# Token-major base steps, two accumulators for the expert tiles, their scalings on VectorE, and the combination by batches

## What was changed

Expert tiles: even and odd tiles add into two DRAM tensors, each add waiting for the one two tiles before. In the scans beside them, the shift and clamp ahead of an exponential (`lay_shift`) and the lower bound of the denominator go from ScalarE to VectorE. The 32 passes over weights for their mean magnitude are spread over every second tile.

Read-back: the 16 pieces of both tensors go to buffers of their own, TensorE turns and adds each pair in one accumulation with the identity, and additions and `Z` go batch by batch, the last two batches between the shared steps; the first eight ratio rows are loaded ahead.

Base steps: tokens are now on the partitions. 128 row blocks of 128 tokens each fill one of four PSUM banks with gate and up; ScalarE takes the silu of 256 columns, and one VectorE instruction multiplies by the coefficient, a column, and by up. GpSimd's multiplication and the coefficient rows' DMAs are gone. The first basis writes `Ssum`, later ones add to it two row blocks at a time. At the end TensorE turns the sum back, ScalarE and VectorE split it.

```diff
-    acc = dram("acc", [T, D], F32)
+    accs = [dram(f"acc{u}", [T, D], F32) for u in range(2)]
     slots = dram("slots", [E0 * T, 2], F32)
-    ck_rows = dram("ck_rows", [KB, T], F32)
...
-    Ssum = sb("Ssum", [P, 2, T], F32, at=g_at)
+    Ssum = sb("Ssum", [P, T // P, HU], F32, at=g_at)
...
+    sgs = sg + cwb
...
-    back = [sb(f"back{u}", [P, D], F32, at=g_at + u * 2048) for u in range(8)]
+    back = [[sb(f"back{u}_{i}", [P, D], F32, at=both + (u * C + i % 4) * T * 4 + i // 4 * S * 4) for i in range(T // P)] for u in range(2)]
...
-    rl = [ro, num]
+    rl = [sb(f"rl{u}", [P, S], F32, at=nf_at + u * S * 4) for u in range(4)] + [kt, ad, num, ro]
...
-    ABS_AT = {20 + k: (("w1", k) if k < 16 else ("w2", k - 16)) for k in range(32)}
+    ABS_AT = {4 + 2 * k: (("w1", k) if k < 16 else ("w2", k - 16)) for k in range(32)}
...
-                    sp.dma_start(acc.rearrange("(q p) d -> p q d", p=P),
-                                 zero[:, :].rearrange("p (o d) -> p o d", o=1).to_broadcast([P, T // P, D])).then_inc(s_ini, 16)
+                    for acc in accs:
+                        sp.dma_start(acc.rearrange("(q p) d -> p q d", p=P),
+                                     zero[:, :].rearrange("p (o d) -> p o d", o=1).to_broadcast([P, T // P, D])).then_inc(s_ini, 16)
...
+        def load_ratios1(lo, hi):
+            for i in range(lo, hi):
+                b = i // C
+                sp.dma_start(rl[i % 8][:, :], ratios[0, i]).then_inc(s_rld[b % 2], 16)
+
+        sp.wait_ge(s_den, 16 + LAYS_EXP - 1)
+        load_ratios1(0, 4)
...
+        load_ratios1(4, 5)
...
             ratio_store(16 + q, *expert_lay(q))
+        sp.wait_ge(s_bw, 2 * (16 + LAYS_EXP))
+        load_ratios1(5, 7)
         sp.wait_ge(s_rst, 16 * LAYS_EXP)
...
-        def load_ratios1(lo, hi):
-            for i in range(lo, hi):
-                if i >= 2:
-                    sp.wait_ge(s_zm, NB * C + i - 1)
-                sp.dma_start(rl[i % 2][:, :], ratios[0, i]).then_inc(s_rld[i % 2], 16)
-
-        load_ratios1(0, 2)
-        sp.wait_ge(s_sca, 16 * NT0)
+        load_ratios1(7, 8)
+        for u in range(2):
+            sp.wait_ge(s_sca[u], 16 * NT0 // 2)
         for i in range(T // P):
-            if i >= 4:
-                sp.wait_ge(s_trx, TURNED0 + i - 3)
-            sp.dma_start(back[i % 4][:, :], acc[i * P:(i + 1) * P, :]).then_inc(s_wld[i % 4], 16)
-        shared_part(14)
-        load_ratios1(2, 2 * C + 2)
-        shared_part(15)
-        load_ratios1(2 * C + 2, 3 * C + 2)
-        shared_part(16)
+            for u in range(2):
+                sp.dma_start(back[u][i][:, :], accs[u][i * P:(i + 1) * P, :]).then_inc(s_wld[i // Q], 16)
+            if i == 7:
+                shared_part(14)
         sp.wait_ge(s_ab, 32)
         mx_load(k)
-        load_ratios1(3 * C + 2, NB * C)
-        shared_part(17)
+        shared_part(15)
+        for b in (2, 3):
+            sp.wait_ge(s_zm, NB * C + C * (b - 1))
+            load_ratios1(b * C, (b + 1) * C)
+            shared_part(14 + b)
...
-        def cw_load(s):
-            n, tt = NK + s, s % 4
-            sp.wait_ge(s_g, 2 * n - 2 * CW_SLOTS + 2)
-            sp.dma_start(cwb[s % CW_SLOTS][:, :], ck_rows[s // 4:s // 4 + 1, tt * S:(tt + 1) * S].to_broadcast([P, S])).then_inc(s_cwb[s % CW_SLOTS], 16)
...
-        for b in range(NB):
-            sp.wait_ge(s_rev[3], b + 1)
-            sp.dma_start(ck_rows[:, b * S:(b + 1) * S], ckT[:, :]).then_inc(s_cst, 16)
-        sp.wait_ge(s_cst, 16 * NB)
-        cw_load(0)
+        sp.wait_ge(s_rev[3], NB)
...
-            if s + 1 < 4 * KB:
-                cw_load(s + 1)
...
+    def lay_shift(v, s, l, i, buf):
+
+        v.wait_ge(s_den, s)
+        v.tensor_scalar(euk[:, :], buf[:, :], ub[:, l, i:i + 1], 30.0, ALU.add, ALU.min).then_inc(s_uk, 1)
...
-    def lay_den(v, s, dst, d_out=df):
+    def lay_den(v, s, dst, d_out=df, guarded=False):
 
         v.wait_ge(s_bw, 2 * s + 2)
-        v.tensor_tensor(dst[:, :], euk[:, :], d_out[:, S - 1:2 * S - 1], ALU.add).then_inc(s_den, 1)
+        if guarded:
+            mine(v, v.tensor_tensor(dst[:, :], euk[:, :], d_out[:, S - 1:2 * S - 1], ALU.add))
+            v.tensor_scalar(dst[:, :], dst[:, :], 1e-8, None, ALU.max).then_inc(s_den, 1)
+        else:
+            v.tensor_tensor(dst[:, :], euk[:, :], d_out[:, S - 1:2 * S - 1], ALU.add).then_inc(s_den, 1)
...
-        def gate(n, m, scale, ready):
-            if ready is not None:
-                v.wait_ge(s_scw, ready)
-                v.tensor_tensor(sg[m][:, :], sg[m][:, :], hbk[m][1][:, :], ALU.mult).then_inc(s_g, 1)
-            else:
-                v.wait_ge(s_silu, 2 * n + m + 1)
-                v.scalar_tensor_tensor(sg[m][:, :], sg[m][:, :], scale, hbk[m][1][:, :], ALU.mult, ALU.mult).then_inc(s_g, 1)
+        def gate(n, m, scale):
+            v.wait_ge(s_silu, 2 * n + m + 1)
+            v.scalar_tensor_tensor(sg[m][:, :], sg[m][:, :], scale, hbk[m][1][:, :], ALU.mult, ALU.mult).then_inc(s_g, 1)
...
-                lay_den(v, s - 1, dens[q % 2], dfs[q % 2])
+                lay_den(v, s - 1, dens[q % 2], dfs[q % 2], True)
+            if lay and not odd:
+                v.wait_ge(s_ktl[m % 2], 48 * (m // 2 + 1))
+                lay_shift(v, s, l, i, (kt, kt_b)[m % 2])
...
         def z_batch(b):
+            v.wait_ge(s_rld[b % 2], 64 * (b // 2 + 1))
             for i in range(b * C, (b + 1) * C):
-                v.wait_ge(s_rld[i % 2], 16 * (i // 2 + 1))
                 v.wait_ge(s_zs, i + 1)
                 z = zs[i % C][:, :]
-                v.tensor_tensor(z, z, rl[i % 2][:, :], ALU.mult).then_inc(s_zm, 1)
+                v.tensor_tensor(z, z, rl[i % 8][:, :], ALU.mult).then_inc(s_zm, 1)
 
         add_back(0)
+        z_batch(0)
         add_back(1)
-        z_batch(0)
-        add_back(2)
         z_batch(1)
-        add_back(3)
         v.wait_ge(s_wsg, 1)
...
@@ -1532,6 +1537,7 @@
         for n in range(N0, N0 + 4):
             shared_step(n, 1.0, n == N0, lambda k: k + 32, wt)
             if n < N0 + 2:
+                add_back(n - N0 + 2)
                 z_batch(n - N0 + 2)
...
-        mine(v, v.memset(Ssum[:, :, :], 0.0))
-
-        def base_half(n, m, s):
-            gate(n, m, None, 2 * s + m + 1)
-            v.wait_ge(s_g, 2 * n + m + 1)
-            st = Ssum[:, m, (s % 4) * S:(s % 4 + 1) * S]
-            v.tensor_tensor(st, st, sg[m][:, :], ALU.add).then_inc(s_sadd, 1)
+        v.wait_ge(s_rev[3], NB)
+
+        def base_pair(j):
+            u, i = j // (T // P // 2), 2 * j % (T // P)
+            g = sgs[j % 4]
+            for h in range(2):
+                half_ = slice(h * HU, (h + 1) * HU)
+                v.wait_ge(s_bs, 2 * j + h + 1)
+                v.scalar_tensor_tensor(g[:, half_] if u else Ssum[:, i + h, :], g[:, half_], ck[:, i + h, u:u + 1],
+                                       quad[(2 * j + h) % 4][:, HU:2 * HU], ALU.mult, ALU.mult).then_inc(s_bg, 1)
+            if u:
+                v.wait_ge(s_bg, 2 * j + 2)
+                at_least(v, s_ba, j - 2 * KB + 1)
+                st = Ssum[:, i:i + 2, :].rearrange("p i k -> p (i k)")
+                v.tensor_tensor(st, st, g[:, :], ALU.add).then_inc(s_ba, 1)
...
-            base_half(n, 0, s)
+            base_pair(2 * s)
             ternary(s, 32 + done, done, 0 if s < 16 else 1)
             done += 1
             if turn == 1:
                 lay_backward(v, ls, l, i, 0)
-            base_half(n, 1, s)
+            base_pair(2 * s + 1)
...
+        def sum_lo(tt):
+            for m in range(2):
+                v.wait_ge(s_sh, 2 * tt + m + 1)
+                r = 2 * (tt % 2) + m
+                v.tensor_tensor(W[1][1][:, r, :], hbk[tt % 2][m][:, :], W[1][0][:, r, :].bitcast(F32), ALU.subtract).then_inc(s_sl, 1)
+
+        sum_lo(0)
+        sum_lo(1)
         for tt in range(4):
+            if tt:
+                if tt + 1 < 4:
+                    sum_lo(tt + 1)
             for d in range(C):
...
+        def shifted(s):
+            a.wait_ge(s_uk, s + 1)
+            a.activation(euk[:, :], euk[:, :], ACT.Exp).then_inc(s_euk, 1)
+
+        def guarded_guess(s, den_, inv_):
+            a.wait_ge(s_den, s + 1)
+            a.activation(inv_[:, :], den_[:, :], ACT.Ln).then_inc(s_taba, 2)
+            a.wait_ge(s_taba, 3 + 2 * s + 2)
+            a.activation(inv_[:, :], inv_[:, :], ACT.Exp, scale=-1.0).then_inc(s_inv0, 1)
...
-            a.activation(ckT[:, :], obk[2 if b < NB - 1 else 1][0:KB, :], ACT.Copy).then_inc(s_rev[3], 1)
+            a.activation(ck[:, b * Q:(b + 1) * Q, :].rearrange("p q e -> p (q e)"), obk[2 if b < NB - 1 else 1][:, 0:Q * KB], ACT.Copy).then_inc(s_rev[3], 1)
...
-            at_least(a, s_sca, 16 * (t - 2))
+            at_least(a, s_sca[(t - 3) % 2], 16 * ((t - 3) // 2 + 1))
...
-                    guess(s - 1, dens[q % 2], invs[q % 2])
+                    guarded_guess(s - 1, dens[q % 2], invs[q % 2])
                 if lay:
```

(161 more changed lines are left out.)

## The program it belongs to

```
# scan part of a block (four of them): per channel, forwards and backwards over the tokens
ek = exp(min(k, 30)); ekv = ek * v
nf, nb, df, db = scans of ekv and ek with a decay per channel
euk = exp(min(u + k, 30))
num = nf + nb - ekv + euk * v
den = df + db - ek + euk
out = sigmoid(x) * (num / max(den, 1e-8)) * (0.8 + 0.2 * tf)

# first feed-forward part: 16 experts, 4 chosen for each token, and a shared part
g = silu(xt @ we1[e]) * (xt @ we3[e]) * cw[:, e]
moe_out += g @ we2[e]
x = x + shared / 5 + moe_out * 4 / 5

# second feed-forward part: 8 bases of 256 hidden channels, mixed by weights for each token
basis = silu(gate) * up                       # tokens x 8 x 256
c[t, k] = sum over chosen e of mix[e, k] * topk_w[t, e] * expert_scale[e]
x = x + (sum_k c[t, k] * basis[t, k, :]) @ w_down + shared
```

## Baseline

| what | value |
|---|---|
| median of 3 runs | 2449.69 us (2436.35 to 2457.81) |
| the profiled execution | 2443.26 us, its span 2441.4 us |
| mean granted TensorE clock | 0.882 of full speed |
| busy: PE, DVE, ACT, POOL | 75%, 69%, 48%, 30% of the span |
| `acc<-oe,slot_token` (L1953) | 80 indirect DMAs, issued from 613.5 to 1139.0 us |
| `back<-acc` (L1076) | 16 DMAs, issued from 1141.7 to 1157.8 us |
| `sg<-sg,cwb` (L1909) | 64 on POOL, begun from 1381.8 to 1846.3 us, median 1282 ns |
| `sg<-sg,bank` (L1276) | 64 on DVE, mean 679 ns |

### One profiled run, no edit

How to read it: one execution, slowest core, us unless ns; L and a number is a source line. 1 busy time by engine, 2 the same in 40 slices (tenths; PEclk the granted TensorE clock), 3 DMA queues, 4 the chain that set the end, 5 groups by cost and what they waited for, 6 DMA issues and landing times.

```text
span 2441.4 us, 25929 instructions
## 1 busy us (share of the span) xinstructions
PE 1823.4 (75%) x7340; PEld 1165.8 (48%) x7340; DVE 1679.1 (69%) x2716; ACT 1165.5 (48%) x1742; POOL 732.0 (30%) x515
## 2 busy tenths in 40 slices
PE   2224989567989898996869788787786378887875
PEld 1113767455444444443657566666665133333332
DVE  7997875556777786876465466666676478888774
ACT  7885112002777887776421232333201466666552
POOL 1211222544444443443512122232322023222222
PEclk6556999778999999998889899899998699999897
DMA  5432120114788777753310123223422600000000
GB/s 187 162 125 86 61 71 22 14 20 126 209 234 207 211 174 191 175 138 117 115 39 1 55 71 98 93 67 99 125 78 57 152 23 26 26 26 26 18 14 13
DMA packets 212264, 229.11 MB, mean 94 GB/s; under 512 B 64623, under 2 KB 140030, under 8 KB 212016
## 3 DMA queue, kind: packets, MB, share of 16 engines
q1 hardware_dynamic: 192128, 193.96, 25.9%
q0 software_dynamic: 20016, 33.73, 7.3%
HBM read 255.01 MB, written 69.60 MB: 133 GB/s over the span
## 4 chain that ended last, share of the span: by engine, by line
DVE 27%; PE 20%; DMA 20%; issue 16%; ACT 12%; POOL 3%; SPq 1%; POOLq 0%; ACTq 0%; DVEq 0%
DMA acc<-oe,slot_token 9%; PE bank L2055 5%; PE bank L2069 3%; DMA wt<-in_L_ffn_w_dram 2%; PE bank L878 2%; DMA wq_up<-wo 2%; PE bank L856 2%; PE bank L2159 1%; DVE nf L1171 1%; PE bank L844 1%; DVE wv L1304 1%; POOL sg L1909 1%; PE bank L803 1%; DVE wo L1310 1%; DVE am L1300 1%
## 5 line engine op out<-in xcount | busy, mean ns | idle before, releaser
L2159 PE MATMUL bank<-ring_all,zTs 128*128 x640 | 299.2, 611 | 9.5 <-issue 7.9
L2055 PE MATMUL bank<-Zh,W1h 128*128 128x512 f32 x448 | 185.5, 414 | 60.2 <-DVE sg L1276 45.2
L1953 POOL DMA_INDIRECT acc<-oe,slot_token x80 | 145.1, 1813 | 282.9 <-DMA acc<-oe,slot_token 203.5
L2055 PE MATMUL bank<-Zh,W0h 128*128 128x512 f32 x448 | 185.1, 413 | 57.9 <-DVE sg L1276 42.5
L1679 ACT ACTIVATE sg<-bank 128x512 f32<-128x512 f32 x112 | 65.5, 593 | 320.4 <-PE bank L2055 306.0
L2159 PEld LDWEIGHTS bank<-ring_all,zTs 128*128 128x128 f32 x640 | 118.3, 195 | 137.2 <-issue 136.6
L2055 PE MATMUL bank<-Zl,W0h 128*128 128x512 f32 x448 | 181.6, 405 | 0.0
L2055 PE MATMUL bank<-Zl,W1h 128*128 128x512 f32 x448 | 181.5, 405 | 0.0
L2055 PE MATMUL bank<-Zh,W1l 128*128 128x512 f32 x448 | 181.2, 404 | 0.0
L2055 PE MATMUL bank<-Zh,W0l 128*128 128x512 f32 x448 | 180.8, 404 | 0.0
L1909 POOL TENSOR_TENSOR sg<-sg,cwb 128x512 f32<-128x512 f32 x64 | 85.9, 1351 | 274.6 <-ACT sg L1679 267.6
(11 more groups left out here) (375 smaller groups left out, 4722.4 us busy)
## 6 DMA issues: line engine op xcount, KB each, us to landing
ring_all<-in_L_ffn_we_dram SPq DMA_DIRECT2D x240, 512.0 KB
wt<-in_L_ffn_w_dram SPq DMA_DIRECT2D x64, 256.0 KB, 3.3
ratios<-ro SPq DMA_DIRECT2D x48, 256.0 KB, 2.3
cwb<-ck_rows SPq DMA_DIRECT2D x32, 256.0 KB, 3.9
r<-ratios SPq DMA_DIRECT2D x32, 256.0 KB, 3.0
raw<-in_L_ffn_ws_dram SPq DMA_DIRECT2D x24, 256.0 KB, 3.5
ek<-fek SPq DMA_DIRECT2D x18, 256.0 KB, 3.8
ekv<-fekv SPq DMA_DIRECT2D x18, 256.0 KB, 5.0
```

Of the source, the lines that this page charges most:

```text
L1953: g.indirect_dma_start(out=acc, out_offset=bass.IndirectOffsetOnAxis(ap=slot_token[:, t:t + 1], axis=0), in_=oe[t % 3][:, :], in_offset=No ...
L2055: last = pe.matmul(hbk[m][k][:, :], W[par][w][:, c, k * HU + m * P:k * HU + (m + 1) * P], Z[act][:, c, tt * S:(tt + 1) * S], start=(c == 0 ...
L2159: mm = pe.matmul(hbk[1][t % 2][:, :], zTs[t % 2][:, c, :], weights(c), start=(c == 0), stop=(c == C - 1))
```

## Forecast, written ahead of the run

The prediction took TensorE's waits to count in two stages: late gathers in the expert tiles, VectorE's multiplication in the base steps. Terms 20 + 45 + 12 - 7 = 70 us saved gave 2380 us, range 2325 to 2432.

## Timing with the edit

Faster: a run takes 3.2% less time than it did.

The kernel takes 2370.69 us (median of 4 runs, 2363.27 to 2372.49) against 2448.4 us before (4 runs, 2436.35 to 2457.81): a ratio of 0.9684, with a 95% interval of 0.9658 to 0.971, so about 78 us less. The profiled executions span 2370.8 and 2441.4 us, 70.6 us apart.

| stage, from mark to mark | before | after | difference |
|---|---|---|---|
| start to the first matmul of the first shared part | 220.8 | 228.7 | +7.9 |
| to the first turned token tile | 375.2 | 384.9 | +9.7 |
| expert tiles, to the last matmul with the experts' second weights | 537.6 | 483.9 | -53.7 |
| read-back, second shared part, router, to the first base matmul | 239.9 | 252.4 | +12.5 |
| base steps, to the first matmul with `w_down` | 477.1 | 438.4 | -38.7 |

What follows compares the result with a forecast made beforehand.

Steps and rivals of the forecast that it cites:

- expert term: Expert tiles: two accumulators return about the 20.0 us of late gathers, ScalarE's lighter load a little more; counted as 20 us.
- read-back term: Read-back: ratio loads leave the path, the first shared step begins earlier; doubled bytes and matmuls take some back; 12 us gained.
- mostly hidden: Expert tiles: GpSimd's 199.7 us of waiting for adds mostly does not reach TensorE; only 20.0 us of late gather does.
- The 46 us that TensorE seemed to idle: Expert tiles: TensorE, busy 91.22 of 100 us, idles some 46 us in 526 us.
- ScalarE's lighter load a little more: Expert tiles: less work on ScalarE returns a little beyond the accumulators' gain, within the 20 us counted.
- VectorE has room for the moved operations: Expert tiles: VectorE's three moved operations fit its free 28 us in 100.
- The rival: Expert tiles: VectorE waits in `lay_shift` for row loads, costing 1.5 us a tile, 120 us, ending near 2500 us; slower: 0.06.
- The base steps: Base steps: without GpSimd's hop and with four banks, half of TensorE's 87.7 us wait for VectorE's multiplication goes, 45 us.
- hardly shrink: Last base steps: VectorE's 29.1 us of waiting for weight loads stays, two tiles sharing one buffer, so they hardly shorten.
- The turned sum: End of the base steps: turning the sum back adds some 7 us, an estimate.

## Looking back

### Why the prediction was right in its sum and off in its terms

The prediction was 2380 us, in a range of 2325 to 2432 us, and the kernel takes 2370.69 us. That the sum came so near is luck: an expert term that was much too small met a read-back term of the wrong sign and losses that had not been foreseen.

**The expert tiles: 20 us forecast, 53.7 us measured. This term was mis-sized, and it is the main cause of the outcome.** The step that failed was that GpSimd's 199.7 us of waiting for landed adds was "mostly hidden", because TensorE was busy 91.22 us in 100 and waited only 20.0 us for late gathers. In fact the adds paced most of the stage: each waits for the one before it, 5.3 us in the median to land and 0.8 us of issuing, and the next gather stands behind it in GpSimd's order. Of the chain that ended last the adds are 39.9% in this stage before and 3.8% after, where TensorE's matmuls take over, 5.82 us a tile. Putting only that wait back into the changed kernel, with both tensors kept, made the stage 46.6 us longer and the kernel 2422.07 us, and the adds 61.2% of the chain again.

Why 20 us was too small can be read in part. The late gathers, 20.0 us of waiting, seem to cost more than the wait: behind five of them TensorE's granted clock fell to 0.50 of full speed, the level of 1.2 GHz, for 3.4 us each, and after the change it is 1.00 in the whole stage. These 17 us at half speed hold some 8.5 us less work, an estimate. No run changed the clock by itself.

The busy share misled too. The 46 us that TensorE seemed to idle were taken as the cap, and 53.7 us came: its idle time fell by 33.4 us (45.4 to 12.0), and its busy time for the same 1440 matmuls by 20.3 us (492.2 to 471.9). Besides the clock, matmuls are pipelined and the profile models their ends, so part of the slow pace can be counted as busy. Between 800 and 900 us, at a granted clock of 1.00 in both traces, TensorE held 269 matmuls before and 305 after, 13% more, while its busy time rose from 90.83 to 99.17 us, by 9%. The Trainium skill, "Perfetto Trace Analysis", section "Identifying the Most-Contended Engine", says that matmul busy time is no good measure of how near a kernel is to its bound, and takes the weight loads' busy share for one measure of it. The traces agree: in the same 100 us the weight loads went from 42.27 to 48.07 us, by 14%.

**"ScalarE's lighter load a little more"** was the right direction and too small: with the scans' operations back on ScalarE alone, the stage was 21.8 us longer and the kernel took 2394.58 us. Together with the adds one at a time it was 62.4 us longer, near the sum of the two, 68.4.

**VectorE has room for the moved operations:** right. They are two instructions for each of the 40 scans and not three (557 instructions in the stage before, 637 after). VectorE is busy 91.56 us in 100 after, and its waits for the silu of an expert tile fell from 117.5 to 23.3 us. The rival, that VectorE would wait for a scan's row load in `lay_shift` and slow each tile by 1.5 us, did not come: that wait is there twice in the stage, 1.0 us in all.

**The base steps: 45 us forecast, 49.6 us measured between the first and the last base matmul.** Right in mechanism and near in size. TensorE's waits for VectorE's multiplication fell from 87.7 to 46.8 us, about half, as forecast; the rest of the 49.6 us lies in its busy time (384.0 to 375.1 us), at a granted clock of 0.93 before and 0.95 after. With GpSimd's multiplication put back alone that stretch was 31.8 us longer (kernel 2401.36 us, the profiled execution 6.2 us above that), with the run-ahead cut from three row blocks to two alone 15.5 us longer (2384.13 us): the removed hop carries most, the deeper run-ahead over four banks most of the rest. VectorE's wait for weight loads stayed, 29.1 to 32.4 us, but the last eight steps did not "hardly shrink": they went from 116.2 to 106.9 us.

**The turned sum: 7 us of cost forecast as an estimate.** From the last base matmul to the first one with `w_down` it is 10.9 us more, and the stretch behind that is 6.2 us shorter, 4.7 us net: the size was about right.

**The read-back: 12 us of gain forecast, 12.5 us of loss measured. This step failed.** The forecast let the ratio loads leave the path, said that the first shared step begins earlier, and took only some of that back for twice the bytes and matmuls. VectorE's waits for ratio loads did go (11.7 us before, none after), but the first step begins 38.9 us behind the last expert matmul, 35.8 before: the tensors' pieces are loaded later, and TensorE waits for a whole batch of them. And the turning of the last two batches, which had lain ahead of the first step, now stands between the steps, on TensorE's chain, with 7.16 and 7.40 us. This is read from the two traces; no run undid it alone, so the cause is argued here and not shown.

**Not foreseen: 17.6 us more ahead of the expert tiles.** 7.9 us of it lie ahead of the first shared matmul. There the second tensor is zeroed, 4 MB in front of a load of `x`: with that zeroing issued later the shared matmuls began at 221.1 us in place of 228.7, and the kernel took 2364.99 us. The other 9.7 us lie between the first shared matmul and the token tiles, and their cause stays open. VectorE's waits for the stores of prepared weights grew there from 49.5 to 58.1 us, and over all traces of changed kernels the two go together: from 56.7 us of these waits and 8.7 us of loss (both parts of the expert change undone) to 63.6 and 15.5 (GpSimd's multiplication put back). Why the stores land later was not tried.

### What to carry to other kernels

When an engine waits long for its own transfers, one behind the other, look at the chain over the whole stage before calling the wait hidden: a ring of dependent adds of 6 us and more a tile paced TensorE, though TensorE showed 91% busy. The share of matmul time is a poor cap for what such a change can give. A tile that TensorE runs through without a wait tells more: in the trace before, one took 6.08 us (from 999.37 us), against 6.72 us a tile on average (537.6 us for 80), which as an estimate leaves some 51 us of room, and 53.7 us came. And a second accumulator is not free: it has to be zeroed and read back as well, which cost 7.6 us ahead of the stage and part of 12.5 us behind it here, and where its transfers are queued decides what they hold up.

### What the runs showed of the hardware

An accumulating indirect DMA of 128 rows of 512 floats lands in 2.70 us behind the last expert weights (the last two adds of the kernel before, from 1135.47 and 1138.98 us). Of all its 80 the median is 5.3 us and the longest 10.1 us, at a DMA share of 0.64 to 0.81 between 600 and 1100 us. So an add's landing time, measured by itself, would not have shown the pace it sets in the stage.

TensorE's granted clock fell to 0.50 of full speed (1.2 GHz) for 3.4 us behind five waits of 1.6 to 2.8 us for a gather, and not behind a sixth of 2.4 us. In the changed kernel, where TensorE's longest such wait is 1.4 us, it did not fall in this stage; with the adds one at a time again it did, for 13.6 us.

GpSimd's multiplication of 128x256 from SBUF, put back into the changed kernel, takes 732 ns, and VectorE's instruction that multiplies by a column and by a PSUM operand at once 473 ns, against 414 ns for its product without the column: on VectorE the scaling costs 59 ns where the hop cost 732 ns and a handover.
